# One program for three blocks, the first FFN layer threaded through the long convolution, and normalization shared by two engines

### What is the reference?

```python
xn = layernorm(x)                                  # over 2048 features
q, k, v = xn @ Wq.T + bq, xn @ Wk.T + bk, xn @ Wv.T + bv
q, k = dwconv3(q), dwconv3(k)                      # causal, 3 taps, per channel
kv = k * v
y = irfft(rfft(kv, 8192) * rfft(ssm_kernel, 8192))[:4096]   # causal, 2048 taps
y = (y + kv * D_skip) * q
h = xn @ W1.T                                      # 2048 -> 8192
a = gelu(clip(round(h / 0.1), -32768, 32767) * 0.1)
out = x + (y @ Wo.T + bo) + a @ W2.T
```

### What was edited?

The three blocks become one program per engine, without barriers. On PE, DVE and ACT six FFN chunks run ahead of the convolution, two in each of its 8 groups, and eight around its last inverse transforms; the other 98 follow. DVE finishes the products of a group within the same round instead of one round later, and the rings are smaller: X 5 to 4, KH 4 to 2, sd 3 to 2, ssm 8 to 4, fw 4 to 2. `kvt` loads of the first group start during k and v; q loads and y stores move from POOL to SP. Every second tile of tokens is normalized by ACT instead of DVE. At the end of the kernel ACT issues the stores of the output and SP only the loads. The residual tiles no longer share memory with the rounding buffers.

The core of the diff (the new functions are written out anew in the whole, the lines below are those that differ in what is done):

```diff
@@ DVE, layer norm
+            E.tensor_scalar_mul(k.nm[:, 0:1], mv[:, 2:3], -1.0)
...
+        if n % 2:
+            if n >= 10:
+                ch = qconv(n - 10, ch)
+            continue
@@ ACT, layer norm
+    def apply_odd(n):
+        E.wait_ge(k.std_ok, n + 1)
+        E.activation(k.nm[:, 1:2], k.nm[:, 0:1], AF.Identity, scale=ivs[:, 2:3]).then_inc(k.nm_ok, 1)
+        E.wait_ge(k.x_in[n % 3], 16 * (n // 3 + 1))
+        if n >= 2:
+            E.wait_ge(k.tp_ok, 2 * (n - 1))
+        E.wait_ge(k.nm_ok, n // 2 + 1)
+        E.activation(k.xn[1][:, :], k.xt[n % 3][:, :], AF.Identity, bias=k.nm[:, 1:2], scale=ivs[:, 2:3]
+                     ).then_inc(k.normed_a, 1)
...
+            sqrt(n + 1)
+            if n % 2 == 0:
+                apply_odd(n + 1)
@@ PE, convolution
+    for j in range(6):
+        ffn1(j)
+    E.wait_ge(k.tab_in, 32)
+    for i in range(NG):
+        unit(i, "k", 3)
+        unit(i, "f", 0)
+        ffn1(6 + 2 * i)
+        unit(i, "f", 1)
+        unit(i, "k", 2)
+        unit(i, "f", 2)
+        if i >= 1:
+            inverse(i - 1, 0)
+        unit(i, "k", 1)
+        unit(i, "f", 3)
+        ffn1(7 + 2 * i)
+        if i >= 1:
+            inverse(i - 1, 1)
+        unit(i, "k", 0)
+        unit(i, "f", 4)
+    for j in range(22, 28):
+        ffn1(j)
+    inverse(NG - 1, 0)
+    ffn1(28)
+    ffn1(29)
+    inverse(NG - 1, 1)
+    for j in range(30, 128):
+        ffn1(j)
@@ DVE, convolution
-            for i in range(NG + 1):
-                if i < NG:
-                    sumdiff(i, 0)
-                if i >= 1:
-                    step(i - 1, 3)
...
+    for j in range(6):
+        rounding(j)
+    E.wait_ge(k.v_mm, 96)
+    for i in range(2):
+        E.wait_ge(k.kv_st[i], 128)
+    sumdiff(0)
+    sumdiff(1)
+    for i in range(NG):
+        sumdiff(5 * i + 2)
+        step(i, 3)
+        rounding(6 + 2 * i)
+        dfold(i)
+        sumdiff(5 * i + 3)
+        step(i, 2)
+        if i >= 1:
+            gate(i - 1, 0)
+        sumdiff(5 * i + 4)
+        step(i, 1)
+        rounding(7 + 2 * i)
+        if i >= 1:
+            gate(i - 1, 1)
+        if i + 1 < NG:
+            sumdiff(5 * i + 5)
+        step(i, 0)
+        if i + 1 < NG:
+            sumdiff(5 * i + 6)
+        combine(i)
+    for j in range(22, 28):
+        rounding(j)
+    gate(NG - 1, 0)
...
@@ ACT, convolution
+    for i in range(NG):
+        for u in PACKS[0] + PACKS[1]:
+            evict(i, *u)
+        gelu(6 + 2 * i)
+        for u in PACKS[2] + PACKS[3]:
+            evict(i, *u)
+        gelu(7 + 2 * i)
@@ SP and ACT, end of the kernel
-            for o in range(32):
-                eo, tc = o // 8, o % 8
-                E.wait_ge(o_ok, o + 1)
-                E.dma_start(out=e["out"][128 * tc:128 * tc + 128, 512 * eo:512 * eo + 512],
-                            in_=xr[o % 4][:, :]).then_inc(o_st[o % 4], 16)
...
-                if o + 4 < 32:
-                    xr_load(o + 4)
+    for o in range(4, 32):
+        E.wait_ge(k.o_st[o % 4], 16 * (o // 4))
+        xr_load(o)
...
+    for o in range(32):
+        eo, tc = o // 8, o % 8
+        E.wait_ge(k.o_ok, o + 1)
+        E.dma_start(out=k.out[128 * tc:128 * tc + 128, 512 * eo:512 * eo + 512], in_=k.xr[o % 4][:, :]
+                    ).then_inc(k.o_st[o % 4], 16)
```

More of the change, by code:

```diff
@@ new lines, in build_nc @@
+    k.out = nc.dram_tensor("out", [NOWN, D], F32, kind="ExternalOutput").ap()
+    k.q_sp, k.kv_sp, k.y2_sp = scr("q_sp", (D, NOWN)), scr("kv_sp", (D, NKV)), scr("y2_sp", (D, NOWN))
+    mem = Mem(nc)
+    A, M, T = Mem.A, Mem.M, Mem.T
+    k.w = [mem.at(f"w{i}", Mem.W + 4096 * i, 2048) for i in range(4)]
+    k.xo = mem.at("xn_own", Mem.XO, 16 * 1026)
+    k.y2t = mem.at("y2t", Mem.XO, 16 * NOWN)
+    k.tabf, k.tabi = mem.at("tab_f", T, 4096), mem.at("tab_i", T + 8192, 4096)
+    k.wo = mem.at("wo_t", T, 8192)
@@ new lines, in build_nc @@
+    k.con = mem.at("cons", M, 288, F32)
+    k.st6, k.mv = mem.at("ln_st", M + 1152, 48, F32), mem.at("ln_mv", M + 1344, 4, F32)
+    k.ivs, k.rv = mem.at("ln_ivs", M + 1376, 4, F32), mem.at("ln_rv", M + 1408, 4, F32)
+    k.nm = mem.at("ln_nm", M + 1440, 2, F32)
+    k.ident = mem.at("identb", M + 1472, 128)
+    k.xn = [mem.at(f"xnb{i}", M + 2048 + 4096 * i, 2048) for i in range(2)]
+    k.qpre = [mem.at(f"qpre{i}", M + 10240 + 2080 * i, 1026) for i in range(2)]
+    k.qy = [mem.at(f"qy{i}", M + 2048 + 2048 * i, 1024) for i in range(4)]
@@ L190, in qkv_block @@
[L190 to L220, removed]
@@ L236, in _ @@
[L236 to L246, removed]
+            sync_program(E, k)
@@ L263, in _ @@
[L263 to L271, removed]
+            gpsimd_program(E, k)
         @blk.tensor
         def _(E):
[L275 to L286, removed]
@@ new lines, with ffn_bank, fb_count, wait_normed @@
+X_LAST = [1, 2, 3, 4, 4]
+LATE_BANK = {22: 6, 23: 7, 24: 0, 25: 1, 26: 2, 27: 3, 28: 6, 29: 7, 30: 0, 31: 1}
+def ffn_bank(j):
+    if j < 6:
+        return j
+    if j < 22:
+        return 6 + j % 2
+    if j < 32:
+        return LATE_BANK[j]
+    return (j - 30) % 8
+def fb_count(n):
+    return 36 * (n // 5) + 4 * UPOS[("f", n % 5)] + 4
+def wait_normed(E, k, n):
+    if n % 2:
+        E.wait_ge(k.normed_a, n // 2 + 1)
+    else:
+        E.wait_ge(k.normed, n // 2 + 1)
+def sync_program(E, k):
+    E.dma_start(out=k.con[:, 0:NCON], in_=k.con_d).then_inc(k.con_in, 16)
+    for n, t in enumerate(ORDER):
+        if n >= 3:
+            wait_normed(E, k, n - 3)
+        E.dma_start(out=k.xt[n % 3][:, :], in_=k.x[128 * t:128 * t + 128, :]).then_inc(k.x_in[n % 3], 16)
+        if n >= 12:
+            c = n - 12
+            E.wait_ge(k.qc_ok, c + 1)
+            E.dma_start(out=k.q_sp[128 * c:128 * c + 128, :], in_=k.qcv[c % 2][:, :]).then_inc(k.q_st[c % 2], 16)
+    for c in range(13, 16):
+        E.wait_ge(k.qc_ok, c + 1)
+        E.dma_start(out=k.q_sp[128 * c:128 * c + 128, :], in_=k.qcv[c % 2][:, :]).then_inc(k.q_st[c % 2], 16)
+    def kvt_load(n):
+        i, j = n // 6, n % 6
+        for h in range(2):
+            E.wait_ge(k.kv_st[h], 16 * (i + 1))
+        if n >= 8:
+            E.wait_ge(k.sd_ok, 5 * ((n - 8) // 6) + min((n - 8) % 6, 4) + 1)
+        E.dma_start(out=k.kvt[n % 8].rearrange("p (k c) -> p k c", k=4),
+                    in_=k.kv_sp[GC * i:GC * i + GC, P * j:P * j + P], transpose=True).then_inc(k.t_in[n % 8], 16)
+    def q_load(n):
+        E.dma_start(out=k.qy[n % 4][:, :], in_=k.q_sp[128 * n:128 * n + 128, :]).then_inc(k.q_in[n % 4], 16)
+    def y_store(n):
+        E.wait_ge(k.y_ok, 2 * n + 2)
+        E.dma_start(out=k.y2_sp[128 * n:128 * n + 128, :], in_=k.qy[n % 4][:, :]).then_inc(k.y_st[n % 4], 16)
+    for c in range(EC):
+        E.wait_ge(k.v_ev, 6 * (c + 1))
+        E.dma_start(out=k.kv_sp[128 * c:128 * c + 128, :], in_=k.kv[c % 2][:, :]).then_inc(k.kv_st[c % 2], 16)
+        if c == 3:
+            for n in range(5):
+                kvt_load(n)
+        if c == 4:
+            E.wait_ge(k.q_st[0], 128)
+            E.wait_ge(k.q_st[1], 128)
+            E.wait_ge(k.tp_ok, 50)
@@ new lines, in sync_program, with xr_load @@
+    E.wait_ge(k.v_mm, 94)
+    for i in range(NG):
+        for j in range(6):
+            if 6 * i + j >= 5:
+                kvt_load(6 * i + j)
+        if i >= 2:
+            for n in (2 * i - 4, 2 * i - 3):
+                y_store(n)
+            for n in (2 * i, 2 * i + 1):
+                E.wait_ge(k.y_st[n % 4], 16 * (n // 4))
+                q_load(n)
+    for n in range(2 * NG - 4, 2 * NG):
+        y_store(n)
+    for i in range(4):
+        E.wait_ge(k.y_st[i], 64)
+    def xr_load(o):
+        eo, tc = o // 8, o % 8
+        E.dma_start(out=k.xr[o % 4][:, :],
+                    in_=k.x[2176 + 128 * tc:2304 + 128 * tc, 512 * eo:512 * eo + 512]).then_inc(k.xr_in[o % 4], 16)
@@ new lines, in bo_load @@
+    def bo_load(eo):
+        E.dma_start(out=k.bo[eo % 2][:, :], in_=k.bo_rep[:, 512 * eo:512 * eo + 512]).then_inc(k.bo_in[eo % 2], 16)
+    for o in range(4):
+        xr_load(o)
+    E.wait_ge(k.f_mm, 128)
+    for h in range(4):
+        E.dma_start(out=k.y2t[:, 4096 * h:4096 * h + 4096].rearrange("p (h t) -> p h t", h=4),
+                    in_=k.y2_sp[512 * h:512 * h + 512, :].rearrange("(h p) t -> p h t", h=4)).then_inc(k.y_in, 16)
+    E.wait_ge(k.a_ok, 128)
+    bo_load(0)
+    bo_load(1)
@@ new lines, in sync_program, with w_load @@
+    for o in range(4, 32):
+        E.wait_ge(k.o_st[o % 4], 16 * (o // 4))
+        xr_load(o)
+        if o % 8 == 4 and 2 <= o // 8 + 1 < 4:
+            bo_load(o // 8 + 1)
+    for i in range(4):
+        E.wait_ge(k.o_st[i], 128)
+def w_load(E, k, i):
+    if i < 16:
+        src = k.wq[i]
+    elif i < 48:
+        src = (k.wv if i % 2 else k.wk)[(i - 16) // 2]
+    elif i < 112:
+        src = k.w1[i - 48]
+    else:
+        src = k.w2[i - 112]
+    E.dma_start(out=k.w[i % 4][:, :], in_=src).then_inc(k.w_in[i % 4], 16)
```

(301 more changed lines are left out.)

814 lines of the change are left out of this document (230 added, 584 removed).

### Where does the old version spend its time?

The page is one execution under the profiler, slowest core; times in us unless marked ns, Lnnn a source line. Parts: engine busy times, 40 slices in busy tenths (PEclk is TensorE's granted clock), DMA queues, the critical chain, the costliest instruction groups (busy, mean ns, idle before and its releaser), DMA issues. The chain is left out here.

```text
span 2348.5 us, 30065 instructions; the slowest of 8 cores (2290.6 to 2348.5 us)
## 1 busy us (share of the span) xinstructions
PE 2144.2 (91%) x11664; PEld 1132.0 (48%) x11664; DVE 1028.3 (44%) x1560; ACT 419.8 (18%) x736; POOL 133.6 (6%) x252
## 2 busy tenths in 40 slices
PE   2899999999999988989883999999999979799799
PEld 1665444444444437767661444444444434344344
DVE  6886353443534435999996444444420100100101
ACT  2442110111101006545550111111110000000000
POOL 0000000000000000001000000000000000000000
PEclk9999999999999999999996999999999989899899
DMA  7784321222212328334400654545465455544541
GB/s 199 202 216 106 70 43 39 54 41 54 41 33 53 59 54 131 68 80 92 83 19 19 107 80 73 81 73 81 73 147 95 95 107 81 112 90 86 116 77 63
DMA packets 104636, 199.22 MB, mean 85 GB/s; under 512 B 56880, under 2 KB 57008, under 8 KB 100528
## 3 DMA queue, kind: packets, MB, share of 16 engines
q0 software_dynamic: 33552, 119.59, 30.6%
q1 hardware_dynamic: 70944, 77.71, 11.6%
HBM read 266.51 MB, written 29.36 MB: 126 GB/s over the span
## 5 line engine op out<-in xcount | busy, mean ns | idle before, releaser
L816 PE MATMUL ps<-w,a 128*128 128x512 bf16 x2048 | 450.5, 383 | 49.0 <-DVE xr L859 49.0
L800 PE MATMUL ps<-xn_own,w 128*128 128x512 bf16 x2048 | 445.0, 379 | 9.3 <-PEq L494 9.3
L816 PEld LDWEIGHTS ps<-w,a 128*128 128x128 bf16 x2048 | 201.8, 99 | 297.1 <-issue 60.5
L800 PEld LDWEIGHTS ps<-xn_own,w 128*128 128x128 bf16 x2048 | 198.7, 97 | 255.6 <-issue 13.5
L323 PE MATMUL ps<-xn_halo,w 128*128 128x410 bf16 (+1 forms) x1280 | 224.5, 336 | 1.8 <-ACT xn_halo L467 1.8
L334 PE MATMUL ps<-xn_halo,w 128*128 128x512 bf16 x1024 | 223.7, 378 | 0.0
L859 DVE TENSOR_TENSOR xr<-ps,xr 128x512 f32<-128x512 f32 x32 | 22.0, 688 | 447.7 <-PE ps L825 447.7
L837 DVE TENSOR_SCALAR fw<-ps 128x512 f32<-128x512 f32 x128 | 88.5, 692 | 230.1 <-PE ps L800 230.1
L323 PEld LDWEIGHTS ps<-xn_halo,w 128*128 128x128 bf16 x1280 | 123.9, 97 | 101.1 <-issue 2.0
L429 DVE SCALAR_TENSOR_TENSOR kv<-ps,cons,kconv 128x512 bf16<-128x512 f32 x96 | 72.0, 750 | 224.2 <-PE ps L334 224.2
L598 PE MATMUL ps<-ssm,tab_f 128*128 128x256 bf16 x1024 | 129.8, 290 | 40.9 <-ACT X L622 29.6
(11 more groups left out here) (69 smaller groups left out, 1559.6 us busy)
## 6 DMA issues: line engine op xcount, KB each, us to landing
w<-w POOLq DMA_DIRECT2D x128, 512.0 KB, 5.6
xt<-x_slab SPq DMA_DIRECT2D x25, 1024.0 KB, 7.3
kv_sp<-kv SPq DMA_DIRECT2D x16, 768.0 KB, 8.1
w<-wq POOLq DMA_DIRECT2D x16, 512.0 KB, 8.7
w<-wk POOLq DMA_DIRECT2D x16, 512.0 KB, 5.1
w<-wv POOLq DMA_DIRECT2D x16, 512.0 KB, 7.6
ssm<-ssm POOLq DMA_DIRECT2D x32, 256.0 KB, 6.8
wo_t<-wo POOLq DMA_DIRECT2D x4, 2048.0 KB, 16.3
```

What stands on the lines that cost most here:

```text
L800: mm = E.matmul(bank(j % 8), w[i % 4][:, 128 * h:128 * h + 128], xo[:, o:o + 512], start=(h == 0), stop=(h == 15))
L816: mm = E.matmul(bank(tc), a[:, 1024 * c + 128 * tc:1024 * c + 128 * tc + 128], w[i % 4][:, 512 * k:512 * k + 512], start=(c == 0), stop=False)
```

### How long did it take before?

| what | value |
|---|---|
| median of 3 runs | 2348.87 us (2344.79 to 2415.6) |
| profiled execution, own time | 2350.06 us |
| its span, slowest core (6) | 2348.5 us |
| spans of cores 0 to 7 | 2303.5, 2303.4, 2298.6, 2348.2, 2290.6, 2320.9, 2348.5, 2298.4 us |
| mean granted clock, cores 0 to 7 | 0.980, 0.980, 0.983, 0.974, 0.984, 0.978, 0.971, 0.984 |
| busy on core 6 | PE 2144.2, DVE 1028.3, ACT 419.8 us |
| PE waiting for the first normalized tiles (L284 for L394) | 54.8 us in 16 waits, longest 21.0 |
| forward DFT matmuls (L598), inverse (L572) | 278.1 us in 2304, 58.0 us in 256 |
| first FFN layer, matmuls (L800) | 445.0 us in 2048, so 3.48 us a chunk of 16 |
| its rounding on DVE (L837, L840, L843) | means 692, 427 and 427 ns |
| its gelu on ACT (L866) | mean 629 ns |
| one normalized tile on DVE (L394), one statistics pass (L354, 4 a tile) | means 1346 and 680 ns |

### Did it help?

The kernel now needs 6.1% less time.

The changed kernel takes 2200.74 us (median of 4 runs, 2197.52 to 2202.51) where the kernel before took 2346.83 beside it (median of 4): a ratio of 0.9388, 95% interval 0.9357 to 0.9418, so 6.1% faster. The forecast was 2240 us, 2205 to 2290, so the time is 4 us under its range.

A forecast was written before the change was run, and what follows sets the result against it. PE was taken to bound the kernel, busy 2144 of 2348.5 us, the rest nearly all a handful of waits. 2349 - 64 - 35 - 4 - 5 gave about 2241; predicted 2240 us, range 2205 to 2290.

The forecast's parts named there:

- waiting in the convolution and at its borders: Convolution and two block borders: of PE's 93.8 us of waits on core 6, some 30 stay and 64 are saved.
- waiting at the output: Output: with stores on ACT loads no longer queue behind the next store; 35 us of core 6's 49.0 us wait go.
- matmuls that take less time (clock): Fewer gaps keep the clock nearer full than the 0.77 at the convolution's end: 5 us.
- normalization on ACT: Normalization: ACT's share relieves DVE, but transfers are already 0.73 busy in that stretch: 4 us.
- DVE sets the pace of a group: Convolution: DVE is the fuller engine, 281 of 300 us against PE's 259, so PE takes FFN chunks where it waited.
- a group would take 53 us: Convolution group: DVE 50 us busy with two roundings, perhaps 53 with small waits; PE has 49, so 4 us of waiting stay.
- The way to the other side: Convolution: shallower rings, no group of lead, 66 us a group instead of 53, output wait stays: 2389 us; no separate chance.

### Why was the prediction right in its direction and too cautious in its size?

Forecast was a gain of 108 us: 69 from the convolution with its two borders (64 of waiting, 5 of clock), 35 from the output, 4 from normalization. Measured were 146 us. The main cause is the one that was named: chunks of the first FFN layer run on PE where it waited for DVE. With the same single program and all 128 chunks behind the convolution the kernel took 2274.5 us instead of 2202.2, so 72 us hang on where the chunks stand. Step by step, each step measured as a kernel of its own (kv blocks loaded untransposed in all, which alone changed the time by nothing measurable):

| step | time, us | gain |
|---|---|---|
| the kernel before | 2339.9 | |
| stores of the output on ACT | 2294.5 | 45 |
| the single program, no barriers, DVE without a group of lag | 2274.5 | 20 |
| six chunks in front of the convolution, eight around its last inverse | 2249.6 | 25 |
| two chunks in each group | 2202.2 | 47 |

The sum is 138 us; that it is not 146 is within what executions of the kernel before differ by (2325 to 2358 us). The 20 us are the least sure: the 95% intervals of the two ratios, 0.9733 to 0.9815 and 0.9610 to 0.9737, touch.

The mechanism was right, and three terms of the sum were too small. On the core shown, the slowest of its execution both before and after, 149.0 us went:

| term | forecast, us | measured on that core, us |
|---|---|---|
| waiting in the convolution and at its borders | 64 | 76.5 |
| waiting at the output | 35 | 46.6 |
| matmuls that take less time (clock) | 5 | 26 |
| normalization on ACT | 4 | 0 |

- **That DVE sets the pace of a group and that PE has room in it:** right. In a group DVE is busy 43.8 of 46.1 us before and 46.5 of 47.4 after, and two chunks of 3.45 us each lengthened a group by only 1.3 us.
- **That a group would take 53 us, with 4 us of waiting left in each:** the step that failed in the term of 64 us. It began from a group of "some 50 us", which is what the convolution's length over its 8 groups gives (879 to 1281 us); the distance between like units in the timeline is 46.1 us, in which DVE is busy 43.8. With two roundings (2.7 us more of DVE) and 0.9 us of waiting that is the 47.4 measured. PE's part was too large as well: 49 us came from durations summed over rows that held matmuls at the lower clock and the overlap of neighbours, against 45.4 us of work in a group. So 17 us of waiting were left in the whole convolution, not 30.
- **That the clock gives 5 us:** the term that was most too small; 26 us were measured, 15.8 between v and the FFN and 10.3 behind. Before, a unit behind a 3.1 us wait mostly took 5.3 or 6.5 us instead of 3.66, the inverse behind the 30.6 us wait 8.5 instead of 7.1, and the 505 matmuls behind each long wait at the output 111.0 to 112.0 us, where a core with a wait of only 0.6 us took 109.2. These extra microseconds stood in the rows as PE work and were forecast to stay, but they belong to the waits and went with them. Where the chunks fill the waits, the granted clock of 960 to 1200 us rose from 0.96 to 0.99, and of the whole kernel from 0.971 to 0.990.
- **That 35 us of the output's wait go:** right in its cause, too small; the prediction gave no reason for the 14 us that it let stay. Alone it gave 45 us. The prediction put it as loads that queue behind the next store; in the traces the stores are held as well: each stood behind a load that waited for the store before to land. That made 4.1 to 5.9 us a tile (8.9 at one column block), against 3.46 us in which PE finishes one. So the first residual load of the next column block slid towards the 2 MB load of the weight. This is a cliff. On the eight cores of the execution shown, at the ends of 24 column blocks, that load was issued ahead of the weight 18 times, and PE waited 0.5 to 7.2 us; six times it came behind, DVE held the last output of the block for it, and PE waited 15.1 to 21.0 us. So a core lost between 2 and 49 us. Which cores are the long ones changed from execution to execution, and the time is that of the slowest of eight. Once stores and loads are issued by two engines the load is 3.0 us or more ahead at all 24 ends, and the whole wait goes (49.0 to 2.4 us).
- **That normalization on ACT gives 4 us:** wrong, it gave nothing (2202.2 us with it, 2201.6 without). The first tiles wait for their transfers: DVE's idle time for them went from 22.4 to 29.7 us as its work shrank.
- **The way to the other side, shallow rings that make each step wait for three engines in turn:** it did not come about. From the second group on PE waits about 2 us in a group, and DVE 1.9 us at most for an eviction. A loop through three engines does show in the kernel without chunks inside the groups, but it holds a group at 47.8 us, far from the 66 feared.

The page Perfetto Trace Analysis of the Trainium skill, section Optimization Strategy, says that where the most contended engine changes over a kernel, interleaving the regimes may help. This case's runs agree: 72 us between chunks behind and chunks inside. The page DMA: Bandwidth & Descriptors of the Trainium skill, section Rules for kernel authors, says that spreading transfers over several issuing engines brings no bandwidth and saves issue time only. Here it brought 45 us; the traces show whence: stores no longer stand in one program behind loads that wait for the store before, so loads are issued earlier and miss the big load.

### What carries over to other kernels?

Where one stretch is paced by VectorE and another by TensorE, put the second's chunks into the first's waits, and take the pace from the start-to-start distance of like instructions in the timeline, not from summed durations or a length divided by a count. A matmul that is slow behind a wait is part of that wait: count it as time that can go. And where a program issues loads and waiting stores in one order, see at what pace that order lets them go and what the loads then fall behind; a wait that hits a few cores by chance is paid in full when the slowest core is the time.

### What did the runs show of the hardware that was not expected?

The lower clock can close a loop between engines. In the kernel without chunks inside the groups PE waits 6.09 us, the next 32 matmuls take 6.3 us instead of 3.66, and DVE then waits 3.02 us for their result, so that 3 us less work on DVE shortened the group by nothing (47.8 against 47.4 us); the granted clock of 960 to 1200 us was 0.93 there and 0.99 with the chunks. That the clock closes the loop is read from the trace; no run held the clock and left the rest as it was. In the kernel before, the clock was 0.50 while PE stood from 1250 to 1272 us, which is the 1.2 GHz level, and a wait of 3.14 us was followed sometimes by a slow unit (6.54 us) and sometimes by one at full pace (3.65 us).

A 256 KB load issued 0.35 us after a 2 MB load of another queue took 17.1 us to land, as long as the big one (17.3), where the median of such loads was 4.0 us. On the eight cores of that execution the five such loads issued 0.3 to 2.8 us behind the big one took 13.6 to 17.1 us, and the 18 issued 0.2 to 5.0 us ahead of it 3.1 to 6.9 us.
